# Turned target one-hots made on DVE from a loaded list, and a longer POOL lead, in a four-layer graph kernel

## The edit

DVE takes the smallest target of each group off the group's targets during the setup and writes the list to DRAM (`dstq_list`). In the third round SP loads the list of a group, broadcast to 128 partitions, into `ohT`, and DVE compares it in place with the partition's number (`target_marks`). PE's transposes and ACT's copies are gone from that branch. POOL's gathers of the third round no longer wait for `m_h` of two groups before; those of the second round wait for the sums of six groups before in place of two.

```diff
-NEAR = 2
+DEEP = 6
...
+        dstq_list = scratch("dstq_list", (NG, GE), BF16)
...
+        m_list = [c_list, sem("m_list")]
...
             sp.dma_start(srcq_list[:, :], lists16).then_inc(c_list, 16)
+            sp.dma_start(dstq_list[:, :], targets16).then_inc(c_list, 16)
...
-            sp.wait_ge(c_list, 48)
+            sp.wait_ge(c_list, 64)
...
+            def load_targets(g):
+                b = g % 2
+                if g >= 2:
+                    sp.wait_ge(m_exp[b], g // 2 + 1)
+                sp.dma_start(ohT[:, b, :], dstq_list[g:g + 1, :].broadcast_to([P, GE])).then_inc(m_list[b], 16)
...
                 for g in range(2):
                     load_window(g, window_base(0, g), 0, 0)
+                    load_targets(g)
                     load_sources(g, slice(g, g + 1))
                 for g in range(NG):
...
                     keep_rows(g % NS, g, slice(g * P, (g + 1) * P))
                     if g + 2 < NG:
                         load_window(g % 2, window_base(g // 2 + 1, g % 2), 0, g // 2 + 1)
+                        load_targets(g + 2)
...
             for g in range(NG):
-                if g >= NEAR:
-                    pool.wait_ge(r_seg[(g - NEAR) % 2], nwin * (R1.g0 + (g - NEAR) // 2 + 1) + 1)
+                if g >= DEEP:
+                    pool.wait_ge(r_seg[(g - DEEP) % 2], nwin * (R1.g0 + (g - DEEP) // 2 + 1) + 1)
                     pass_waits(pool)
                 gather_group(g, ht_rows, reli, slots)
...
                     pool.wait_ge(w_back[g % NS], wide_kept(g // NS - 1))
-                if g >= NEAR:
-                    pool.wait_ge(m_h[(g - NEAR) % 2], nwin * ((g - NEAR) // 2) + 2)
-                    pass_waits(pool)
...
             with act.If(more < 1):
-                turned_onehots(0, 0)
                 for g in range(NG):
                     b, it = g % 2, g // 2
                     gelus(b, it, it + 1)
-                    if g + 1 < NG:
-                        turned_onehots(1 - b, (g + 1) // 2)
                     halves(b, it)
                     weigh_rows(b, g % NS, g)
...
             with pe.If(more < 1):
-                turn(0, 0)
                 expand(0, 0)
                 for g in range(NG):
                     b, it = g % 2, g // 2
                     if g + 1 < NG:
-                        turn(1 - b, (g + 1) // 2)
                         expand(1 - b, (g + 1) // 2)
...
+            link(dve.tensor_scalar(small[0:NG, 4:5], small[0:NG, 0:1], float(MAXBASE), None, ALU.min))
+            link(dve.tensor_scalar(targets16.rearrange("g (j p) -> g p j", p=P), raw[RDST][0:NG, :].rearrange("g (p j) -> g p j", j=TPG),
+                                   small[0:NG, 4:5], None, ALU.subtract))
...
+                def target_marks(g):
+
+                    b = g % 2
+                    dve.wait_ge(m_list[b], (64, 0)[b] + g // 2 * 16 + 16)
+                    dve.tensor_scalar(ohT[:, b, :], ohT[:, b, :], pcol[:, 0:1], None, ALU.is_equal).then_inc(m_ohT[b], 1)
                 bases = {0: load_base(0, 0)}
+                target_marks(0)
                 compare16(0, bases[0], 0, 0)
                 for g in range(NG):
                     b, it = g % 2, g // 2
+                    if g + 1 < NG:
+                        target_marks(g + 1)
                     dve.wait_ge(r_land[g % NS], wide_landed(g // NS))
                     add_expanded(b, it, wide[g % NS])
```

More of the change, by code:

```diff
@@ L177, in gnn_program @@
         ohN, ohT = (late[:, k * GE:(k + 1) * GE].bitcast(BF16).rearrange("p (b n) -> p b n", b=2) for k in (1, 2))
-        lists16 = late[0:NG, 0:GE // 2].bitcast(BF16)
+        lists16, targets16 = (late[0:NG, k * GE // 2:(k + 1) * GE // 2].bitcast(BF16) for k in range(2))
         marked = [xsb[:, b * GE:(b + 1) * GE] for b in range(2)]
@@ L341, in gnn_program @@
         d_t = sem("d_t")
-        d_sq = sem("d_sq")
         d_v = sem("d_v")
@@ L1076, in _ @@
             act.wait_ge(d_t, 1)
-            act.activation(droot[:, :], ps4[:, 0:NB], ACT.Sqrt, bias=onec[:, :]).then_inc(d_sq, 1)
+            act.activation(droot[:, :], ps4[:, 0:NB], ACT.Sqrt, bias=onec[:, :]).then_inc(k_ready, 1)
             def scale_rows(g):
@@ L1995, in _ @@
             dve.wait_ge(s_zero, 1)
-            dve.wait_ge(c_list, 48)
+            dve.wait_ge(c_list, 64)
             def first_norm(c):
@@ L2179, in _ @@
                 finish_degrees(NG - 1)
-            dve.wait_ge(d_sq, 1)
+            dve.wait_ge(k_ready, 3)
             dve.reciprocal(dinv[:, :], droot[:, :]).then_inc(d_v, 1)
```

## The computation

```python
row, col = (edge_index[0], edge_index[1])
edge_feat = jnp.concatenate([x[row], x[col]], axis=-1)
h = jax.nn.gelu(edge_feat @ mlp_w1 + mlp_b1, approximate=False)
edge_weight = jax.nn.sigmoid(h @ mlp_w2 + mlp_b2)[:, 0]
...
deg = jax.ops.segment_sum(ew_f, col_f, num_segments=n)
dinv = jnp.where(deg > 0, jax.lax.rsqrt(deg), 0.0)
norm = dinv[row_f] * ew_f * dinv[col_f]
xt = x @ conv_w
msg = xt[row_f] * norm[:, None]
out = jax.ops.segment_sum(msg, col_f, num_segments=n)
```

## Baseline

| what | value |
|---|---|
| median of 3 runs | 4898.45 us |
| the profiled execution | 4892.52 us |
| its span | 4890.7 us |
| POOL busy over the span | 2407.9 us (49%) |
| PE busy over the span | 3448.1 us (71%) |
| third round, 2250 to 3270 us: PE, DVE, ACT, POOL busy | 376.27, 578.38, 433.83, 724.24 us |
| third round: granted TensorE clock | 0.52 |
| third round: DMA share, GB/s | 0.71, 200 |
| first gather of the third round, last one | starts at 2206.5 us, at 3189.2 us |

### Profiler output for the unedited kernel

One profiled execution on the slowest core, in us unless ns is written; L12 is line 12 of the kernel. 1 busy time (PEld: TensorE's weight loads), 2 busy tenths in 40 slices (PEclk: granted clock), 3 DMA queues, 4 the chain that ended last, 5 costly groups with the idle time before them and its releaser, 6 DMA issues. The chain is left out here.

```text
span 4890.7 us, 67074 instructions
## 1 busy us (share of the span) xinstructions
PE 3448.1 (71%) x22480; PEld 2261.1 (46%) x22480; DVE 2393.0 (49%) x5699; ACT 1327.2 (27%) x3055; POOL 2407.9 (49%) x2412
## 2 busy tenths in 40 slices
PE   3888888885677676663333333366769999999997
PEld 3555455453445444442222222266755555555554
DVE  6655555554556656645555555557761030311303
ACT  1232233332222222223444444446650010100101
POOL 3777777765777777757777777721100000000001
PEclk8999999997888888875555555579989999999998
DMA  3344444442333333326777777766667758577674
GB/s 103 105 124 122 122 127 130 132 129 86 93 103 98 102 94 98 102 81 181 201 197 197 200 198 201 199 226 234 238 224 295 306 215 313 217 304 296 226 306 145
DMA packets 509165, 863.97 MB, mean 177 GB/s; under 512 B 111676, under 2 KB 284776, under 8 KB 508869
## 3 DMA queue, kind: packets, MB, share of 16 engines
q1 hardware_dynamic: 345136, 545.24, 32.0%
q0 software_dynamic: 90496, 189.62, 15.5%
q10 hardware_dynamic: 73236, 125.49, 7.0%
HBM read 632.93 MB, written 227.18 MB: 176 GB/s over the span
## 5 line engine op out<-in xcount | busy, mean ns | idle before, releaser
L1607 PE MATMUL psS<-big,xsb 128*128 128x448 f16 x2744 | 971.9, 354 | 16.2 <-issue 8.4
L1607 PE MATMUL psA<-big,xsb 128*128 128x448 f16 x2744 | 971.4, 354 | 0.0
L742 POOL DMA_INDIRECT big<-ht_rows,reli x784 | 786.5, 1003 | 275.3 <-issue 229.5
L742 POOL DMA_INDIRECT big<-xw_rows,srci x784 | 765.3, 976 | 310.8 <-issue 238.7
L772 POOL DMA_INDIRECT big<-axt_rows,srci x784 | 745.1, 950 | 262.9 <-issue 233.3
L1351 PE MATMUL psS<-big 128*128 128x128 f32 x3136 | 501.9, 327 | 315.7 <-DMA big<-ht_rows,reli 314.2
L1351 PEld LDWEIGHTS psS<-big 128*128 128x128 f32 x3136 | 470.9, 238 | 386.8 <-DMA big<-ht_rows,reli 351.8
L1487 PE MATMUL ps<-identh,xsb 128*128 128x128 bf16 x784 | 101.5, 311 | 547.3 <-DVE xsb L2100 547.3
L2315 DVE SCALAR_TENSOR_TENSOR acc<-psS,invs,acc 128x448 f32 x56 | 38.3, 684 | 913.3 <-PE psA L1607 913.3
L805 POOL DMA_DIRECT2D x_rows<-y x12 | 11.3, 945 | 961.3 <-DVE y L2358 940.3
L871 ACT CAST xsb<-ps 128x416 f16<-128x416 f32 x392 | 197.8, 505 | 756.7 <-PE ps L1388 756.7
(11 more groups left out here) (277 smaller groups left out, 5037.0 us busy)
## 6 DMA issues: line engine op xcount, KB each, us to landing
big<-A_rows SPq DMA_DIRECT2D x112, 2744.0 KB, 13.2
A_rows<-xsb ACTq DMA_DIRECT2D x196, 416.0 KB, 2.7
xg_rows<-big SPq DMA_DIRECT2D x98, 512.0 KB, 3.8
big<-xg_rows SPq DMA_DIRECT2D x98, 512.0 KB, 3.8
marks_rows<-big SPq DMA_DIRECT2D x98, 354.0 KB
big<-marks_rows SPq DMA_DIRECT2D x98, 354.0 KB, 4.6
big<-srcq_list SPq DMA_DIRECT2D x98, 256.0 KB
ht_rows<-big ACTq DMA_DIRECT2D x28, 512.0 KB, 3.0
```

The source lines that it names most:

```text
L742: pool.indirect_dma_start(ring[g % len(ring)][:, j * D:(j + 1) * D], None, table[:, :], bass.IndirectOffsetOnAxis(ap=lists[:, g * TPG + j: ...
L1607: m = pe.matmul(sums, xs[:, t, k, :], Aring[:, r, :, t, :], start=(t == 0), stop=(t == NB - 1))
```

## Expected

POOL's issuing bounded the third round at 10.05 us a step; the new ring of 9.6, 3.5 and 0.66 us makes 13.8, 3.7 more, 97 times, about +360 us, with under 10 for setup and extra DVE work: 5260 us, range 5150 to 5360.

## Timing with the edit

The kernel now needs 8.0% more time.

The changed kernel takes 5291.74 us (median of 8 runs, 5288.98 to 5295.53) against 4898.18 us before (8 runs): a ratio of 1.0804, with a 95% interval of 1.0793 to 1.0816, or 394 us more. The profiled execution has a span of 5291.0 us.

The account below looks back on a forecast made before the run.

Parts of the forecast that it names:

- closed ring: Third round: the add of g+1 now waits for the weighing of g; 13.8 us a step, 3.7 over POOL's, about +360 us.
- The way to the other side: Third round: lists land before DVE comes, the compare fits in 2.23 us idle; about 4898 us, chance of the same 0.05.
- That the limit before was POOL's issue: Third round: 784 gathers take 745.1 us, issue between them 233.3, waiting for DVE only 5.2; longer lead cannot shorten it.
- That freed PE and ACT would bring nothing: Third round: taking work off PE and ACT cannot shorten the 10.05 us step, which POOL's issuing sets.
- The sum of the ring: Third round, one step: 9.6 us to the list's issue, 3.5 for its landing, 0.66 for the compare; together 13.8 us.
- from the add to the issue of the list: Third round: DVE's add to the end of SP's window issue, 10.29 us before, forecast 9.6 without ACT's copy.
- from the issue to the landing: Third round: SP's 256 KB list load, behind a 512 KB store in the same queue, estimated at 3.5 us.
- from the start of the compare to the add: Third round: DVE's new compare of the list, put at 0.66 us like the one at L2090.
- The chain: Third round: the stretch from DVE's add through tanh and weighing to the end of the window's issue, forecast at 9.6 us.
- the 0.7 us that I took off for ACT's copy: Third round: the 1.01 us copy (L1038) that held back tanh and weighing goes; 0.7 us taken off 10.29.
- The landing: Third round: 3.5 us for the list's 256 KB, set beside 3.8 us for the 512 KB store ahead of it.
- the 10 us allowed for it: Outside the third round's steps: setup with one more list to store, plus DVE's extra work elsewhere, under 10 us.

## Looking back

### Why the prediction was right, and which terms were off

**The main cause.** The change made a closed ring out of two orders that do no harm one without the other: DVE makes the next group's marks ahead of this group's add, and SP loads their list behind the store of the weighed rows of the group before. The step of the third round is then a full chain through DVE, ACT, SP and a DMA landing: 14.00 us, where POOL's issue alone had given 10.03. It was shown from both sides: with the list loaded ahead of that store, and nothing else moved, the kernel took 4911.3 us; with the marks moved to the end of DVE's step, and nothing else moved, 4907.5; against 5291.7 with the change and 4895.1 before. In both, all of the added loads and compares are still done. The way to the other side that the prediction named, that the lists land before DVE comes for them, did not come about: DVE stood for 744.2 us at the compares, waiting for them, though the adds behind them do not use their results. The page "PSUM — Partial Sum Buffer" of the Trainium skill, section "Engine vs sequencer instructions", says that the queues of VectorE, ScalarE and GpSimd are strictly first in, first out; the trace agrees, with those 744.2 us.

**That the limit before was POOL's issue**, so that a longer lead would bring nothing, held. With POOL's longer lead put alone into the old kernel nothing changed (ratio 1.0002, 0.9992 to 1.0012), and the waits that the lead removes had been 5.2 us in all. The lead did come about in the changed kernel: POOL ran ahead until its seven buffers were full and then waited 311.6 us for stores. A lead helps only an engine that waits for what the lead removes.

**That freed PE and ACT would bring nothing** held: PE is busy for 98 us less and ACT for 91 us less, and even with the ring opened, by the list loaded ahead of the store, the kernel was no faster than before (4911.3 against 4895.1 us). Their work was off the path that sets the round's pace.

**The sum of the ring.** The prediction added up 13.8 us from rows of the kernel before; a step of the changed kernel's timeline has 14.11, and the mean is 14.00. By terms, forecast and measured in that step: from the add to the issue of the list 9.6 and 8.77; from the issue to the landing 3.5 and 4.94; from the start of the compare to the add 0.66 and 0.40. Two terms were clearly mis-sized, one each way. That the sum came so near, and the time with it (5260 us forecast, 5291.7 measured), is in part luck; that the ring closes, and is longer than POOL's step, is not.

*The chain* got shorter by more than the 0.7 us that I took off for ACT's copy. The rows of the kernel before on which this rests (start us, us, what):

```profile
2601.22 1.81 DVE L2100 TENSOR_SCALAR xsb<-big,dstf 128x128 bf16 x8 [0.72 <-issue]
...
2603.58 0.69 DVE L2122 TENSOR_REDUCE zed<-xsb 128x8 f32<-128x512 f32 x1
...
2605.07 0.30 ACT L1046 ACTIVATE tanhz<-zed,mb2r 128x8 f32<-128x8 f32 x1
```

The copy's removal gave 0.77: tanh started 0.80 us after the reduction ended, and in the changed kernel it starts 0.03 after. Another 0.79 came from DVE: the eight small compares started 1.59 us after the add started, and now 0.80 after. Over the round, in the kernel before and in the changed one (busy us, mean ns | idle before, releaser):

```profile
L2100 DVE TENSOR_SCALAR xsb<-big,dstf 128x128 bf16 x784 | 171.5, 316 | 84.6 <-issue 84.5
...
L2105 DVE TENSOR_SCALAR xsb<-big,dstf 128x128 bf16 x784 | 165.8, 290 | 0.7
```

A stretch that DVE had spent in issue now takes 0.7 us in place of 84.6. The reason for that is not shown.

*The landing* was put too short by 1.4 us. For a load of 256 KB I had taken a little off the 3.8 us of a 512 KB store, and the list stood in SP's queue behind such a store and a window load. On the page of the changed kernel the store takes a median of 3.7 us and the list 4.8, so the landing did not go by the bytes: half of them took longer. The page "DMA: Bandwidth & Descriptors" of the Trainium skill, section "Anatomy of one DMA — SWDGE (gpsimd) path", gives for a DMA that POOL issues about 2.0 us and the bytes at 436 GB/s; that would make 2.6 us of the 256 KB, as an estimate from the page. The list is issued by SP, and its 4.8 us do not come out of that. The store ahead of it is not the only reason: with the list loaded ahead of the store of the weighed rows, behind the store of the marks, it still took a median of 6.0 us from its issue to the compare in the 48 of 98 steps in which DVE waited for it. What each neighbour in the queue adds was not separated.

**The rest of the difference.** The two profiled executions, whose spans differ by 400.3 us, have it in three parts: 385.5 us from the first add of the round to the last, 13.6 before the first and 1.2 after the last. Of the 13.6, the longer setup is 3.7: the first gather starts at 87.4 us and not at 83.7. That stayed within the 10 us allowed for it. The other 10 are put down to the scatter of single executions: in the three other kernels that have the same setup and the same first two rounds, the gathers of the third round begin 8.7 to 12.2 us earlier than in the changed one, and with the longer lead put alone into the old kernel they began 9.5 us later than before while its median did not move.

**What the added work costs once the ring is open:** 0.25 to 0.3%, 12 to 16 us, or 3 to 4% of the loss. Besides the setup, the third round's gathers take 962 to 964 ns each in place of 950, which is 784 times 12 to 14 ns, or 9 to 11 us. The traces put this on the compares: in every kernel, each gather that took over 995 ns ran beside one of DVE's compares, of 128x128 or of 128x1024, or began within 0.06 us of the end of one; those without a compare beside them took 945 to 948 ns in the mean, and 963 at most. With the list ahead of the store, gathers beside compares of 128x1024 account for 10.7 of the 13.4 us that all gathers take over 945 ns; in the kernel before for 0.9 of 4.2. No run took away the loads alone or the compares alone, so this rests on where the long gathers lie.

### What to carry to other kernels

When work is moved to a new place "a group ahead", follow its input back through every in-order queue, the one that issues the loads too: a load placed behind a store that waits for the end of the current step turns the prefetch into a link of that step. Then add up the ring that results and compare it with the pace of the old limit; if the ring is longer, move the load ahead of the late store or the use behind the step's own work. And before taking waits from an engine, look at what its idle time is: where it is its own issue, as here, a longer lead gives nothing.

### What the runs showed of the hardware that was not expected

The compares of 128x1024 in bf16 on DVE and POOL's indirect gathers slow each other a little, and which of the two is slowed depends on when the compare starts within a gather. Lines of the third round, the source marks before, in the changed kernel, with the list ahead of the store and with the marks last (busy us, mean ns | idle before, releaser):

```profile
L2090 DVE TENSOR_SCALAR big<-big,pcol 128x1024 bf16<-128x1024 bf16 x98 | 59.6, 608 | 0.0
...
L2095 DVE TENSOR_SCALAR big<-big,pcol 128x1024 bf16<-128x1024 bf16 x98 | 49.9, 509 | 2.0 <-DMA big<-srcq_list 2.0
...
L2096 DVE TENSOR_SCALAR big<-big,pcol 128x1024 bf16<-128x1024 bf16 x98 | 48.5, 495 | 29.6 <-DMA big<-srcq_list 29.5
...
L2095 DVE TENSOR_SCALAR big<-big,pcol 128x1024 bf16<-128x1024 bf16 x98 | 49.3, 503 | 12.4 <-DMA big<-srcq_list 11.4
```

It is not a matter of how much POOL rests: in the last two kernels it issues without a break, as it did before (264 us of idle time over the round in both, 263 before), and the marks are short all the same. In the kernel before, 89 of the 97 source marks that ran among the gathers began 0.5 to 0.7 us after a gather did, and these took 621 ns in the mean; the other 8 took 480. In the changed kernel only 17 of 92 began there, and took 632 ns; the other 75 took 484. Where the compare began in the gap between two gathers, the cost was on the other side: 48 source marks did so with the list ahead of the store, they took 485 ns in the mean, and the gathers behind them 1093 in place of 945. The Trainium skill's page "DMA: Bandwidth & Descriptors", section "SWDGE vs HWDGE vs iDMA", says that the descriptors of POOL's DMAs are written to SBUF and that DVE can lock POOL out of it during some of its modes; the numbers fit such a conflict, but no run here isolated it, and its size is one to two tenths of a microsecond, not the length of a compare.

A DMA that is issued later need not land later by as much: put 0.74 us further back in SP's step, behind 256 KB more, the list made the step only 0.42 us longer. Of two 256 KB loads that SP issues one after the other, the first took longer to issue: the list 0.69 us and the source list behind it 0.45 in the changed kernel, the source list 0.68 and the list behind it 0.45 with their order turned round (medians).
